# Two graph layers on one core: new step orders for the five engines

### Which function is being tuned?

```python
h = relu(layernorm(x))                                   # layer 0
q, k, v = heads(h @ Wq + bq), heads(h @ Wk + bk), heads(h @ Wv + bv)
probs = softmax(q @ k.T / 8 + where(adj, 0, -9e15))      # 6 heads, 256 x 256
x = x + merge(probs @ v) @ Wf + bf
h = relu(layernorm(x))                                   # layer 1
f = h @ W                                                # 12 heads of 32
th = tanh(f)
s = (th @ w_src) + (th @ w_dst).T                        # 256 x 256 a head
a = softmax(where(adj, leaky_relu(s, 0.2), -999))
out = elu(a @ f + b)
gate = sigmoid(h @ H_w.T + H_b)
x = x + gate * out + (1 - gate) * h
```

### What does the change do?

The five lists are replaced by others with the same steps. Phases change names too: most of what was done one batch ahead is now written as two ahead, and so on, which shifts the iteration and not by itself the distance between steps. On TensorE, PV1 0 and PV1 1 follow one another (before, PT1 8 stood between them), PV0 0 and PV0 1 follow one another (before, PV0 1 and PV0 2), DST 0 and DST 1 too; GATE 0 stands before the PV1 pair, and QK 0 between PT1 8 and PT1 9. The lists of the other engines follow. The adjacency matrix of a batch is loaded after its rows, in the same iteration. No function of the kernel is changed.

```diff
     "PE": steps("""
-        C PT1 9, A QK 0, B GATE 0, A QK 1, C PT1 10, C PT1 11, B GATE 1, P LN_T0 0, A PT0 0, C PV1 2, B DST_T 0,
-        A QK 2, A PT0 1, C OUT_T 0, P LN_T0 1, B DST 0, C OUT_T 1, A PT0 2, A PV0 0, B DST 1, P Q 0, A PT0 3,
-        P K 0, P K 1, A PT0 4, P Q 1, A PT0 5, A PV0 1, A PV0 2, B DST 2, B PT1 0, B DST 3, B PT1 1, A OUT0 0,
-        B PT1 2, A OUT0 1, B PT1 3, P Q 2, B DST 4, B PT1 4, P V 0, P V 1, B PT1 5, A LN_T1 0, A LN_T1 1, P K 2,
-        B PT1 6, B DST 5, A HEADS 0, A HEADS 1, B PT1 7, B PV1 0, B PT1 8, B PV1 1
+        L LN_T0 0, B PT1 10, P QK 1, B PT1 11, A GATE 1, L LN_T0 1, P PT0 0, P QK 2, P PT0 1, B PV1 2,
+        A DST_T 0, L Q 0, B OUT_T 0, A DST 0, A DST 1, P PT0 2, L K 0, P PT0 3, B OUT_T 1, P PV0 0, P PV0 1,
+        P PT0 4, P PT0 5, L Q 1, A DST 2, A PT1 0, P PV0 2, A PT1 1, A DST 3, L K 1, P OUT0 0, P OUT0 1,
+        A PT1 2, A DST 4, L Q 2, A PT1 3, L V 0, L V 1, A PT1 4, A DST 5, P LN_T1 0, P LN_T1 1, A PT1 5, L K 2,
+        A PT1 6, P HEADS 0, P HEADS 1, A PT1 7, P GATE 0, A PV1 0, A PV1 1, A PT1 8, L QK 0, A PT1 9
     """),
     "ACT": steps("""
-        C PT1 8, C EXP1 10, C PT1 9, C EXP1 11, A EXP0 0, B GATE 0, A EXP0 1, C PT1 10, C PT1 11, B GATE 1,
-        P LN_T0 0, A EXP0 2, A EXP0 3, A PT0 0, A PT0 1, P LN_T0 1, B SCALED 0, A EXP0 4, A PT0 2, A PV0 0,
-        A EXP0 5, B SCALED 1, P Q 0, B EXP1 0, C ELU_RELU 0, A PT0 3, C ELU_EXP 0, A PT0 4, A PT0 5, B EXP1 1,
...
+        L LN_T0 0, P EXP0 1, P EXP0 2, B PT1 11, L LN_T0 1, A GATE 1, P EXP0 3, P PT0 0, P PT0 1, P EXP0 4,
+        A SCALED 0, L Q 0, P EXP0 5, P PT0 2, P PT0 3, A SCALED 1, P PV0 0, A EXP1 0, P PT0 4, P PT0 5, P PV0 1,
+        A EXP1 1, A SCALED 2, L Q 1, P PV0 2, A PT1 0, A PT1 1, A EXP1 2, B ELU_RELU 0, A SCALED 3, A EXP1 3,
...
     "SP": steps("""
-        P LOAD_ADJ 0, L LOAD_X 0, C STORE 0
+        L LOAD_X 0, L LOAD_ADJ 0, C STORE 0
     """),
```

More of the change, by code:

```diff
@@ L82 @@
-        P LN_T0 0, A EXP0 2, A EXP0 3, A PT0 0, A PT0 1, P LN_T0 1, B SCALED 0, A EXP0 4, A PT0 2, A PV0 0,
-        A EXP0 5, B SCALED 1, P Q 0, B EXP1 0, C ELU_RELU 0, A PT0 3, C ELU_EXP 0, A PT0 4, A PT0 5, B EXP1 1,
-        A PV0 1, P Q 1, A PV0 2, B SCALED 2, B EXP1 2, B PT1 0, B EXP1 3, B PT1 1, B PT1 2, B SCALED 3,
-        B EXP1 4, B PT1 3, B SCALED 4, B PT1 4, P Q 2, B EXP1 5, P V 0, B EXP1 6, P V 1, A LN_T1 0, A LN_T1 1,
-        B PT1 5, B EXP1 7, B SCALED 5, B PT1 6, B EXP1 8, A HEADS 0, A HEADS 1, B PT1 7, B EXP1 9
+        L LN_T0 0, P EXP0 1, P EXP0 2, B PT1 11, L LN_T0 1, A GATE 1, P EXP0 3, P PT0 0, P PT0 1, P EXP0 4,
@@ new lines @@
+        A SCALED 0, L Q 0, P EXP0 5, P PT0 2, P PT0 3, A SCALED 1, P PV0 0, A EXP1 0, P PT0 4, P PT0 5, P PV0 1,
+        A EXP1 1, A SCALED 2, L Q 1, P PV0 2, A PT1 0, A PT1 1, A EXP1 2, B ELU_RELU 0, A SCALED 3, A EXP1 3,
+        A EXP1 4, A PT1 2, B ELU_EXP 0, A SCALED 4, A EXP1 5, A PT1 3, L V 0, L Q 2, A EXP1 6, L V 1, P LN_T1 0,
+        P LN_T1 1, A PT1 4, A PT1 5, A EXP1 7, A SCALED 5, A EXP1 8, P HEADS 0, P HEADS 1, A PT1 6, A PT1 7,
+        A EXP1 9, P GATE 0, A EXP1 10, A PT1 8, A EXP1 11, A PT1 9, L EXP0 0, A PT1 10
@@ L87 @@
     """),
     "DVE": steps("""
[L89 to L93, removed]
@@ L94 @@
-        A AGGREGATE1 0, B SCORES1 6, L STATS0 0, B SCORES1 7, A LN_T1 0, A LN_T1 1, B SCORES1 8, P K 2,
-        B SCORES1 9
+        L STATS0 0, A LN_T1 0, A LN_T1 1, B SCORES1 8, P K 2, C FINISH 0, A SKIP_H 0, B SCORES1 9, B SCORES1 10,
+        B SCORES1 11, B PV1 0, B PV1 1, P SCORES0 0, P SCORES0 1, C FINISH 1, P NORMP0 0, P SCORES0 2,
+        B RECIP1 0, P SCORES0 3, L LN_T0 0, P NORMP0 1, A SCORE_SUM 0, L LN_T0 1, P SCORES0 4, P NORMP0 2,
+        P NORMP0 3, B PV1 2, A DST_T 0, P SCORES0 5, P NORMP0 4, B OUT_T 0, A SCORES1 0, L K 0, P NORMP0 5,
@@ L96 @@
+        A SCORES1 1, B OUT_T 1, A SCORES1 2, P PV0 0, P PV0 1, A SCORES1 3, P PV0 2, A SCORES1 4, A SCORES1 5,
+        P OUT0 0, L K 1, P STATS1 0, P OUT0 1, P STATS1 1, P AGGREGATE1 0, A SCORES1 6, A SCORES1 7
     """),
     "POOL": steps("""
-        B SCORE_PROD 0, A NORMP0 0, A NORMP0 1, B MASK1 0, A NORMP0 2, A NORMP0 3, C ELU_BIAS 0, P MASK0 0,
-        A NORMP0 4, A NORMP0 5, C OUT_SUM 0, B GATES 0, A RSTD1 0, A NORM1 0, L RSTD0 0, P RES_ROW 0, B SKIP 0,
-        L NORM0 0
+        L RSTD0 0, L NORM0 0, A SCORE_PROD 0, P NORMP0 0, P NORMP0 1, A MASK1 0, P NORMP0 2, P NORMP0 3,
@@ L101 @@
+        P NORMP0 4, A GATES 0, P NORMP0 5, P RES_ROW 0, C OUT_SUM 0, B ELU_BIAS 0, L MASK0 0, P RSTD1 0,
+        P NORM1 0, A SKIP 0
     """),
     "SP": steps("""
-        P LOAD_ADJ 0, L LOAD_X 0, C STORE 0
+        L LOAD_X 0, L LOAD_ADJ 0, C STORE 0
     """),
```

### What did one profiled run look like?

One profiled execution on the slowest core, in us unless ns is written; L12 is line 12 of the kernel. 1 busy time (PEld: TensorE's weight loads), 2 busy tenths in 40 slices (PEclk: granted clock), 3 DMA queues, 4 the chain that ended last, 5 costly groups with the idle time before them and its releaser, 6 DMA issues.

```text
span 1358.3 us, 33510 instructions
## 1 busy us (share of the span) xinstructions
PE 1293.0 (95%) x10502; PEld 905.9 (67%) x10502; DVE 1213.5 (89%) x4457; ACT 1252.5 (92%) x3731; POOL 903.3 (66%) x1106
## 2 busy tenths in 40 slices
PE   2789999999999999999999999999999999999974
PEld 1567677767667776766777676677667677767652
DVE  3569999999999999999999999999999999999885
ACT  4469999999999999999999999999999999999986
POOL 3366676667777667777766777766677776667653
PEclk8899999999999999999999999999999999999997
DMA  4000000000000000000000000000000000000000
GB/s 155 13 14 15 20 20 27 27 27 15 27 17 23 27 27 25 17 27 15 25 27 27 17 26 27 13 27 27 27 16 27 27 13 27 27 26 4 13 13 24
DMA packets 29839, 33.75 MB, mean 25 GB/s; under 512 B 10464, under 2 KB 29664, under 8 KB 29664
## 3 DMA queue, kind: packets, MB, share of 16 engines
q1 hardware_dynamic: 29664, 31.62, 7.4%
HBM read 19.03 MB, written 12.58 MB: 23 GB/s over the span
## 4 chain that ended last, share of the span: by engine, by line
PE 89%; ACT 2%; DVE 1%; issue 1%; POOL 1%; POOLq 0%; DVEq 0%; ACTq 0%
PE job L462 26%; PE pt L535 20%; PE job L476 13%; PE unit L511 7%; PE job L597 7%; PE job L553 7%; PE unit L526 3%; PE job L450 3%; PE job L605 2%; PE job L458 1%; ACT p L715 1%; PE job L587 1%; DVE unit L945 0%; POOL prod L1098 0%; ACT pT L723 0%
## 5 line engine op out<-in xcount | busy, mean ns | idle before, releaser
L715 ACT ACTIVATE p<-y,min 128x256 f32<-128x256 f32 x768 | 396.1, 542 | 1.5 <-DVE min L951 1.4
L535 PE MATMUL pt<-ident,p 128*128 128x128 f32 x2304 | 355.6, 280 | 9.7 <-ACT p L715 5.2
L945 DVE SCALAR_TENSOR_TENSOR unit<-unit,s,dst 128x256 f32<-128x256 f32 x768 | 334.8, 481 | 9.4 <-DVE min L951 0.5
L535 PEld LDWEIGHTS pt<-ident,p 128*128 128x128 f32 x2304 | 265.9, 142 | 86.5 <-issue 43.6
L462 PE MATMUL job<-w,h 128*128 128x384 f16 x1728 | 301.8, 326 | 0.7 <-DVE h L844 0.6
L951 DVE CUSTOM_DVE_ANT_0 y<-unit,mask 128x256 f32<-128x256 f32 x768 | 291.0, 415 | 0.0
L1076 POOL TENSOR_SCALAR p<-p,rec 128x256 f32<-128x256 f32 x384 | 188.3, 507 | 88.3 <-DVE rec L886 82.6
L462 PEld LDWEIGHTS job<-w,h 128*128 128x128 f16 x1728 | 166.5, 98 | 104.7 <-issue 0.8
L723 ACT ACTIVATE pT<-pt 128x512 f32<-128x512 f32 x384 | 232.1, 626 | 1.2 <-PE pt L535 1.1
L672 ACT ACTIVATE p<-y,min 128x256 f32<-128x256 f32 x384 | 191.2, 505 | 36.6 <-PE pt L535 28.1
L476 PE MATMUL job<-h,w 128*128 128x256 f16 x1728 | 216.7, 274 | 1.4 <-DVE h L844 1.4
(11 more groups left out here) (109 smaller groups left out, 2239.9 us busy)
## 6 DMA issues: line engine op xcount, KB each, us to landing
xb<-in_x_dram SPq DMA_DIRECT2D x32, 384.0 KB, 3.4
out_dram<-y SPq DMA_DIRECT2D x32, 384.0 KB, 2.5
pT<-in_w_all_dram SPq DMA_DIRECT2D x4, 576.0 KB, 9.7
adj_raw<-in_adj_dram SPq DMA_DIRECT2D x32, 64.0 KB, 1.9
prod<-in_w_all_dram SPq DMA_DIRECT2D x1, 576.0 KB, 5.2
p<-in_w_all_dram SPq DMA_DIRECT2D x1, 576.0 KB, 9.9
out_row<-in_bf_dram SPq DMA_DIRECT2D x1, 192.0 KB, 4.3
gate_b_row<-in_gate_b_dram SPq DMA_DIRECT2D x1, 192.0 KB, 5.8
```

Source lines behind the costliest of these rows:

```text
L535: last = nc.tensor.transpose(pt_ps[u % 2][:, (2 * hh + kt) * P:(2 * hh + kt + 1) * P], probs[:, u % 3, hh, kt * P:(kt + 1) * P], ident[:])
L715: last = op(p1[:, u % 3, hh, :], y1[:, u % YB, hh, :], ACT.Exp, bias=min1[:, u, hh:hh + 1], scale=-1.0, accum_out=sum1[:, t, h:h + 1])
L945: V.scalar_tensor_tensor(leaky[:, hh * T:(hh + 1) * T], bank[:, hh * T:(hh + 1) * T], s8[par][:, t, h:h + 1], dst5[:, c % 2, hh, :], ALU.a ...
```

### How long did it take before?

| | before |
|---|---|
| time, median of 3 | 1360.45 us |
| profiled execution | 1360.17 us, span 1358.3 us, granted clock 0.981 |
| PE (TensorE matmul) busy | 1293.0 us (95%) |
| ACT (ScalarE) busy | 1252.5 us (92%) |
| DVE (VectorE) busy | 1213.5 us (89%) |
| POOL (GpSimd) busy | 903.3 us (66%) |
| chain that ended last | PE 89%, ACT 2%, DVE 1% |

### Did it help?

Run time went down by 1.1%.

The kernel takes 1345.3 us (median of four runs, 1344.97 to 1345.93) instead of 1360.7: 0.9889 of the time before, 95% interval 0.9876 to 0.9901, 15.4 us less. That is faster, as forecast, by more than twice the 6.4 us that the forecast time stood for, and the time lies 0.7 us under the forecast's range.

A forecast was written before the change was run, and what follows sets the result against it. TensorE's own sequence was taken to bound the kernel; 0.11 plus 0.06 us saved a batch gives 0.17, or 5.4 us over 32 batches, with up to 8 us possible. Expected 1354 us, 8 times in 10 between 1346 and 1364.

The forecast's parts named there:

- TensorE has no idle time, so a reordering can win only at the seams: Steady part: TensorE busy 520.00 of 520.00 us, so its sequence sets batch time; same-work reordering gains only between unlike matmuls.
- ScalarE has 1.2 us of slack a batch, more than the saving needs: ScalarE, steady part: about 1.2 us of slack a batch (16.2 us in 13 batches), enough for the saving.
- 0.17 us a batch from the pair: TensorE, layer 1: adjacent groups save 0.11 us, the transposition moved from between them 0.06; 5.4 us over 32 batches.
- the 8 us it called possible: TensorE, layer 1: up to 8 us come back if a transposition away from any group costs still less.
- Filling and draining: nothing: First and last batches: they keep nearly the same chain, so no gain or loss was counted.
- The feared wait of the second PV0 group: Layer 0, second group behind its probabilities' copy: 0.3 us wait a batch, 9.6 us in all, about 1365 us; slower 0.18.

### Why was the prediction too small?

**The main cause.** The changed kernel is faster mostly because TensorE no longer waits for results that come late from ScalarE, VectorE and GpSimd: waits of 0.06 to 0.14 us, 0.45 us in a batch of 39.75 before and 0.10 of 39.33 after, account for 0.35 of the 0.41 us that a batch became shorter, some 10 of the 15.4 us. The pair of PV1 groups, for all that it saves, has only 0.07 of it net with the other seams. The best evidence: with TensorE's order left as it was, and only one exponential of ScalarE (ELU_EXP, recorded as 0.86 us) taken out of the stretch between PT0 1 and PT1 0 and one multiplication of GpSimd moved ahead of a mask, the period, from one batch to the next, fell by 0.27 us, from 39.75 to 39.48 (the time by 3.9 us, to 1356.5, as the end became 4.1 us longer). With the pair alone it fell by 0.08, and the time, 1359.7 us, could not be told from the one before. Of the waits it is those for ScalarE that count: with the ones for GpSimd and VectorE taken away and ScalarE's work left as it was, the kernel took 1362.3 us.

**"TensorE has no idle time, so a reordering can win only at the seams": the step that failed.** The stretch from 680 to 1200 us showed 520.00 us busy of 520.00 on the old kernel and 519.90 on the new one, which does 49 matmuls more in it. A matmul of 0.27 us recorded is followed by the next after 0.11, so waits of about 0.1 us are counted as work. The Trainium skill states on its page Perfetto Trace Analysis, Identifying the Most-Contended Engine, that matmul busy share is not a good measure of how close a kernel is to roofline; this trace agrees that the share misleads, with 0.45 us of waits a batch under 100% busy. What shows them is the start-to-next-start time of like steps: PT1 1 took 0.54 us where other transpositions took 0.44.

**"ScalarE has 1.2 us of slack a batch, more than the saving needs": misread.** The 1.2 us were not to be had at will. They were the time for which ScalarE stood ahead of EXP0 1 (an exponential of layer 0) and of the copy of PT0 1 until TensorE got there; from there to the copy of PT1 0 it worked without a gap, and TensorE waited 0.14 us for that copy ahead of PT1 2. The runs fit a period set by one loop: TensorE from PT1 2 round to PT0 1, ScalarE from there to PT1 0. (In TensorE's part lies one more detour through ScalarE, which waits 0.21 us for TensorE at SCALED 4, its copy of DST 4, and lets TensorE wait 0.06 at K 2.) Three variants of the old lists bear it out. Narrowing the wait at EXP0 1 moved the 0.97 us to GATE 1 (1360.5 us), giving ScalarE an exponential to do there moved them on to PT0 1 (1360.8 us), and taking two of TensorE's waits away (those ahead of PT0 4 and OUT0 0) made the one ahead of PT1 2 longer by 0.15 us (1362.3 us), each without a gain. Taking ELU_EXP out of the loop's full part did shorten it, by the 0.27 us above. The new lists do that too: both ELU steps stand behind PT1 0 on ScalarE and NORMP0 4, GpSimd's scaling ahead of PT0 4, no longer stands behind two other steps, ELU_BIAS and MASK0; beyond that they put PV0 2, K 1 and both OUT0 between PT1 0 and PT1 2 on TensorE, 5.6 us instead of 2.3, so that the copy of PT1 0 has time. That this last move brings the rest of the lost waits (the run with ELU_EXP moved still waited 0.13 us at PT1 2) is read from the two traces and was not run by itself.

**"0.17 us a batch from the pair": the mechanism was right, the sizes were not.** The prediction took a gain of 0.11 us for two groups side by side and 0.06 for the transposition no longer between them; that sum leads to 1355.0 us, and the forecast of 1354 lies between that and the 8 us it called possible. In the rows the pair saves 0.29 us: 0.14 in the groups (1.86 instead of 2.00), 0.09 for one way in less (the extra time of the step ahead of a group) and 0.06 for one way out less (that of the step behind it). The 0.06 was too small because the transposition compared with had a way in of its own. But other seams gave 0.22 back, which the prediction did not count. QK 2 used to follow the 36-column DST_T and cost no way in; now it follows a transposition, which takes 0.53 instead of 0.44. And three groups that were followed by bf16 matmuls are now followed by float32 transpositions, 0.055 us instead of 0.011 each. Net 0.07 us, 2 us of the kernel. The page TensorEngine Tiling (Array Packing) of the Trainium skill states in Key Properties that changing the tiling mode drains TensorE; this trace fits that, with 0.093 us on the way in (a transposition takes 0.53 us ahead of a group and 0.44 elsewhere), though no row shows the drain itself. With the pair taken apart in the changed kernel the seam came back whole, 0.29 us, and a new wait of 0.11 with it: 1357.8 us, and a period of 39.73 us, so that nearly the whole gain per batch was gone. The same pair was thus worth 0.08 us in the old lists, where its saving came back as a wait for ScalarE, and at least its full price in the new ones: the 0.07 net is its share in the rows, and the new lists need the pair as well as the lost waits.

**"Filling and draining: nothing": off by 3.4 us.** The prediction counted nothing there. The start is 0.4 us longer and the last two batches and their tail 3.8 us shorter. Why the end is shorter was not tried; it is not the pair, since the changed kernel with its pair taken apart has a period of 39.73 us and is still 3 us faster than the old one, with a last part 3.4 us shorter.

**The feared wait of the second PV0 group did not come.** The prediction's way to 1365 us was a wait of 0.3 us a batch there. PV0 0 and PV0 1 together take 1.88 us, no more than the old pair's 1.89.

### What carries over to other kernels?

Where an engine is 100% busy by the profile and another nearly so, compare the start-to-next-start times of like instructions before believing that the first one sets the pace: waits shorter than a matmul's recorded overlap do not show. In a loop through two engines, look for the point at which each waits last and for the full stretch behind it. Here work taken out of that stretch made a batch shorter, and savings elsewhere came back as waits, wholly or for the most part; that putting work between the stretch and its consumer does the same is read from two traces, not tried.

### What did the runs show of the hardware?

Not expected: in these traces the change from full-width matmuls to a group on 32 or 64 columns, or on 64 rows, costs 0.093 us, and back to a float32 transposition 0.055, but back to a bf16 matmul 0.011. From a 36-column transposition (DST_T) to 64-row matmuls there was no way in to pay: DST_T takes 0.217 us ahead of QK 2 in the kernel before and 0.219 ahead of a full-width projection in the changed one.
